# Attention and mixture of experts in one kernel: a new order of the attention's steps, two buffer pairs for the transposed probabilities, and the output's split after the loop

## The chip, the cores and the metric

The kernel runs on one core of a Trainium2 chip. TensorE (PE in the rows) multiplies and transposes, VectorE (DVE) and ScalarE (ACT) move results out of the accumulators (PSUM) and do the softmax and the activations, GpSimd (POOL) scales probabilities and issues the indirect DMAs, and SyncE (SP) issues most other DMAs. The metric is the device time of one launch in microseconds (us). The median of three runs before the change is 592.23 us (591.58 to 592.54).

## The reference

An input of 4 sequences of 512 tokens, 256 wide, is normalised; a latent attention (16 heads) and a mixture of 64 experts both read the normalised rows, and both are added to the input:

```python
xn = _layernorm(x)
# attention: low-rank queries and keys, 64 rotary columns, causal softmax
attn = einsum('bhqd,bhkd->bhqk', q_full, k_full) * scale          # masked
out  = einsum('bhqk,bhkd->bhqd', softmax(attn), v) -> [B, S, H*V] @ w_o
# experts: top 8 of 64 for each token, at most 64 tokens an expert
gate, up = xb @ w_gate[e], xb @ w_up[e]                            # 256 x 96
yb = (silu(gate) * up) @ w_down[e]                                 # 96 x 256
x + out + scatter_add(yb * topk_weight)
```

## The kernel before, in words

A first stage (up to about 200 us) projects keys, queries and routing. Then one loop of 128 units (`UNITS`), written out without a hardware loop, does the attention and the experts together, and a last stage multiplies the attention's result by the output weights and adds everything up.

A unit `g` is one tile of 32 query positions (`t`, 0 to 15) of one sequence, with 8 of the 16 heads (`c = g % 2`). A tile needs `32 * (t + 1)` keys, so `t = 15` is large and `t = 0` small. Two units make a pair `v = g // 2`. For sequences 1 to 3 the pairs go large, small, large, small: 15, 0, 14, 1, 13, 2 and so on to 8, 7. In sequence 0 four large tiles follow each other, then four small ones, and so on (`TORDER`). Beside each unit one of four steps of a pair of experts is done: `f = g % 4`. Step 0 transposes the gathered rows, step 1 makes the gate and up products (L1186), step 2 transposes the activated middle (L1191), step 3 makes the down product (L1196). The four steps hand each other one PSUM bank (bank 7).

Every engine works through its own list in order; semaphores tie the lists together. One unit passes through these steps, each on the engine named:

- TensorE `scores(g)`: two halves of three fp16 products and a mask product (L1134 to L1138), into one of two pairs of banks.
- VectorE `row_max(g)` (L923), ScalarE `exps(g)` (L648), VectorE `recip(g)` (L929), GpSimd `norm(g)` (L459; for the tiles 12 to 15 VectorE does one of the two halves, L934).
- TensorE `probs_t(g)` (L1155): fp32 transposes into banks 4 and 5. VectorE (L940) and ScalarE (L656) copy them into `PT`.
- TensorE `values(v)` (L1166), once for two units: products on 128 x 64 tiles of the array, fp32. The result in bank 6 is split into a high and a low fp16 part by ScalarE (`o_high`, L661) and VectorE (`o_low`, L946).

In iteration `g` of the loop TensorE's list is `experts(g)`, `scores(g + 3)`, in odd iterations `values(g // 2)`, and `probs_t(g + 1)`. VectorE's list is `o_low` (even iterations), `experts(g)`, `row_max(g + 3)`, `recip(g + 2)`, the copy of `g + 1`. For step 1 of an expert pair VectorE's `experts` are four dependent operations after ScalarE's exponential (L671): add, reciprocal, two products (L959 to L965). GpSimd does `norm(g + 2)`, at `g % 4 == 0` the indirect load of the next experts' rows (`fetch`, L449), at `g % 4 == 3` the indirect addition of the finished rows (`add_rows`, L466).

After the loop TensorE makes 16 output tiles of 24 products (`project_out`, L1238) on four banks; SP loads for each tile the input and two sums of the experts once the last `add_rows` has landed; GpSimd adds these (L507, L509), VectorE adds the product (`finish`, L1004), SP stores.

Of the kernel before, what the change touches and what calls it, by code (L numbers as in the profile page):

```python
# [85 lines left out]
def mla_moe_kernel(nc, h, w_q_a, g_q_a, w_q_b, w_kv_a, g_kv_a, w_kv_b, w_o, router_w, w_gate, w_up,  # L86
# [7 lines left out]
    with ExitStack() as ctx:  # L94
# [10 lines left out]
        QW = qreg[:, :].rearrange("p (b t c l k m q) -> p b t c l k m q", b=B, t=NT, c=2, l=2, k=4, m=2)  # L105
        OUTS = qreg[:, :].rearrange("p (r i h l w q) -> p r i h l w q", r=B, i=QB, h=2, l=2, w=HP)
        KT = sb("keys_t", [P, 2, T], F16)
# [89 lines left out]
        at[0] = 0  # L197
        PR = [lot(2 * S).rearrange("p (s k) -> p s k", s=2) for _ in range(4)]
        PT = lot(2 * 2 * S).rearrange("p (c s k) -> p c s k", c=2, s=2)
# [3 lines left out]
        EG, D1, RG, GR, HM = (lot(F) for _ in range(5))  # L203
        HMT = lot(P)
# [13 lines left out]
        at[0] = 0  # L218
        MA, MB, XR, OUT = ([lot(H) for _ in range(4)] for _ in range(4))

        nmax = small[:, 0:8].rearrange("p (g s) -> p g s", s=2)
# [32 lines left out]
        s_pte = [sem(f"s_pte{s}") for s in range(2)]  # L254
        s_pv, s_ohi, s_olo = sem("s_pv"), sem("s_ohi"), sem("s_olo")

# [160 lines left out]
        def _(pool):  # L417
# [35 lines left out]
            def norm(g):  # L453

                _, t, _ = unit(g)
                pool.wait_ge(s_rin, g + 1)
                for s in range(1 if t in DVE_NORM else 2):
                    x = PR[g % 4][:, s, 0:keys(t)]
                    pool.tensor_scalar(x, x, rinv[:, g % 4, s:s + 1], 1.0, ALU.mult, ALU.mult).then_inc(s_nrm[s], 1)  # L459
# [57 lines left out]
        def _(act):  # L517
# [124 lines left out]
            def exps(g):  # L642

                _, t, _ = unit(g)
                n = blocks(t) * P
                act.wait_ge(s_max, g + 1)
                for s in range(2):
                    ins = act.activation(PR[g % 4][:, s, 0:n], bank[:, 2 * (g % 2) + s, 0:n], ACT.Exp,  # L648
                                         bias=nmax[:, g % 4, s:s + 1], accum_out=sums[:, g % 4, s:s + 1])
                ins.then_inc(s_exp, 1)  # L650

            def pt_out(g):
                _, t, c = unit(g)
                n = blocks(t) * P
                act.wait_ge(s_pt[1], g + 1)
                act.activation(PT[:, c, 1, 0:n], bank[:, 5, 0:n], ACT.Copy).then_inc(s_pte[1], 1)  # L656

            def o_high(v):
                b, t, _ = unit(2 * v)
                act.wait_ge(s_pv, v + 1)  # L660
                act.activation(OUTS[:, b // 2, t // 4, b % 2, 0, :, t % 4 * QT:(t % 4 + 1) * QT], heads(bank[:, 6, 0:2 * P], HP),  # L661
                               ACT.Copy).then_inc(s_ohi, 1)
# [43 lines left out]
        def _(dve):  # L706
# [219 lines left out]
            def recip(g):  # L926
# [3 lines left out]
                if t in DVE_NORM:  # L930

                    x = PR[g % 4][:, 1, 0:keys(t)]
# [9 lines left out]
            def o_low(v):  # L942
                b, t, _ = unit(2 * v)
                dve.wait_ge(s_ohi, v + 1)
                o = [OUTS[:, b // 2, t // 4, b % 2, l, :, t % 4 * QT:(t % 4 + 1) * QT] for l in range(2)]
                dve.tensor_tensor(o[1], heads(bank[:, 6, 0:2 * P], HP), o[0], ALU.subtract).then_inc(s_olo, 1)  # L946

            def experts(g):
# [7 lines left out]
                if f == 1:  # L956

                    dve.wait_ge(s_eg, p + 1)
                    dve.tensor_scalar(D1, EG, 1.0, None, ALU.add).then_inc(s_hd, 1)  # L959
                    dve.wait_ge(s_hd, p * 3 + 1)  # L960
                    dve.reciprocal(RG, D1).then_inc(s_hd, 1)
                    dve.wait_ge(s_hd, p * 3 + 2)
                    dve.tensor_tensor(GR, bank[:, 7, 0:F], RG, ALU.mult).then_inc(s_hd, 1)
                    dve.wait_ge(s_hd, p * 3 + 3)
                    dve.tensor_tensor(HM, bank[:, 7, F:2 * F], GR, ALU.mult).then_inc(s_hm, 1)  # L965
                if f == 3:
# [19 lines left out]
            for g in range(UNITS):  # L986
                if g % 2 == 0 and g > 0:
                    o_low(g // 2 - 1)
                experts(g)
                if g + 3 < UNITS:  # L990
# [3 lines left out]
                if g + 1 < UNITS:  # L994
                    pt_out(g + 1)
            o_low(UNITS // 2 - 1)

# [7 lines left out]

            for n in range(4):
                finish(0, n)
            with dve.Fori(1, B) as b:
                for n in range(4):
                    finish(b, n)  # L1010


        @block.tensor
        def _(pe):
# [127 lines left out]
            def probs_t(g):  # L1142
# [3 lines left out]
                for s in range(2):  # L1146
# [7 lines left out]
                    for k in range(blocks(t)):  # L1154
                        ins = pe.transpose(bank[:, 4 + s, k * P:(k + 1) * P], PR[g % 4][:, s, k * P:(k + 1) * P], ident)  # L1155
                    ins.then_inc(s_pt[s], 1)

            def values(v):
# [3 lines left out]

                after(pe, s_olo, v)
                for k in range(blocks(t)):
                    for s in range(2):
                        ins = pe.matmul(bank[64 * s:64 * s + 64, 6, 0:2 * P], V[:, b * QB + k, :],  # L1166
                                        PT[:, :, s, k * P:(k + 1) * P], start=(k == 0), stop=(k == blocks(t) - 1))
                ins.then_inc(s_pv, 1)
# [53 lines left out]
            for g in range(UNITS):  # L1222
                experts(g)
                if g + 3 < UNITS:
                    scores(g + 3)
                if g % 2 == 1:
                    values(g // 2)
                if g + 1 < UNITS:
                    probs_t(g + 1)


            def project_out(b, n):

                after(pe, s_o, b * 4 + n - 3)
                for hp in range(HP):
                    o = [OUTS[:, b // 2, n, b % 2, l, hp, :] for l in range(2)]
                    for k, (x, w) in enumerate(((0, 0), (0, 1), (1, 0))):
# [4 lines left out]
            pe.wait_ge(s_exp, UNITS)  # L1242
            pe.wait_ge(s_olo, UNITS // 2)
            for b in range(B):
# [31 lines left out]
```

## Time and the profile before

| | |
|---|---|
| median of three runs | 592.23 us |
| the profiled execution | 592.17 us, span 590.4 us |
| busy: PE, DVE, ACT, POOL | 544.1, 417.6, 337.7, 325.8 us |
| TensorE's mean granted clock | 0.952 of 2.4 GHz |

The span runs from the first to the last instruction. Matmuls are pipelined and their ends are modelled, so the start of one to the start of the next says more than their busy times. A wait is put down to the instruction that released it.

### The profile page before, as it was taken

Reading aid. Unit: us, or ns where it says so; the run is one execution under the profiler, and the core shown is the slowest. Engines: PE = TensorE matmul, PEld = TensorE weight load, DVE = VectorE, ACT = ScalarE, POOL = GpSimd, SP = SyncE. Lnnn points to the kernel's source line nnn. Section 1 sums busy time; section 2 is a strip of 40 time slices with the busy share of each in tenths; the row PEclk is TensorE's granted clock in tenths of the full one; section 3 lists DMA queues with packets and bytes.
Section 4 is the critical chain, followed back from the end, with each engine's and each line's share of the span. In section 5 each row is a group of like instructions: output and inputs, shape, how many; then the busy total and the mean of one; then the engine's idle time right before and its main releaser. Section 6 shows DMA issues by size and latency. Waiting matters only on the chain.

```text
span 590.4 us, 12483 instructions
## 1 busy us (share of the span) xinstructions
PE 544.1 (92%) x4010; PEld 353.5 (60%) x4010; DVE 417.6 (71%) x1114; ACT 337.7 (57%) x1059; POOL 325.8 (55%) x461
## 2 busy tenths in 40 slices
PE   2979988999899699999999999989999899998995
PEld 2645554555455466566655667556676566766885
DVE  5657745989899686777777777777877777774111
ACT  2765643656667665766656666566666666764000
POOL 0033014988789735666654666546675464764553
PEclk9995557999999999999999999999999999999999
DMA  8995643000000232343432434333343333421764
GB/s 273 210 377 181 115 84 105 2 2 1 0 0 1 14 92 61 83 103 81 101 81 62 104 79 107 77 84 86 75 108 75 98 74 73 105 38 19 226 212 134
DMA packets 76009, 56.11 MB, mean 95 GB/s; under 512 B 28592, under 2 KB 74544, under 8 KB 75696
## 3 DMA queue, kind: packets, MB, share of 16 engines
q1 hardware_dynamic: 68816, 45.51, 27.6%
q0 software_dynamic: 6144, 9.44, 9.3%
q8 instruction: 32, 0.52, 0.4%
q10 hardware_dynamic: 992, 0.43, 0.3%
q14 instruction: 25, 0.20, 0.1%
HBM read 38.86 MB, written 13.34 MB: 88 GB/s over the span
## 4 chain that ended last, share of the span: by engine, by line
PE 49%; DVE 7%; issue 5%; POOL 5%; ACT 1%; DMA 1%; POOLq 0%; SPq 0%; DVEq 0%
PE psum L1166 13%; PE psum L1155 13%; PE psum L1134 5%; PE psum L1136 4%; PE psum L1135 4%; PE psum L1186 4%; DVE small L923 3%; POOL work L507 2%; PE psum L1196 2%; POOL work L509 2%; PE psum L1138 1%; PE psum L1179 1%; DVE work L940 1%; DVE queries L857 1%; DMA first_by_slot<-first_tokens 1%
## 5 line engine op out<-in xcount | busy, mean ns | idle before, releaser
L459 POOL TENSOR_SCALAR work<-work,small 128x32 f32<-128x32 f32 (+15 forms) x224 | 112.5, 515 | 127.5 <-DVE small L929 127.4
L648 ACT ACTIVATE work<-psum,small 128x512 f32<-128x512 f32 (+3 forms) x256 | 133.0, 533 | 3.8 <-DVE small L923 3.0
L656 ACT ACTIVATE work<-psum 128x512 f32<-128x512 f32 (+3 forms) x128 | 57.0, 445 | 109.9 <-PE psum L1155 109.7
L1155 PE MATMUL psum<-constants,work 128*128 128x128 f32 x640 | 97.0, 282 | 0.6 <-DVE work L940 0.3
L923 DVE TENSOR_REDUCE small<-psum 128x2 f32<-128x832 f32 (+15 forms) x128 | 92.0, 718 | 6.9 <-PE psum L1138 6.3
L1166 PE MATMUL psum<-work,values 128*64 128x256 f32 x640 | 83.2, 389 | 9.0 <-DVE work L940 8.9
L1155 PEld LDWEIGHTS psum<-constants,work 128*128 128x128 f32 x640 | 68.0, 141 | 29.3 <-issue 19.4
L1102 PE MATMUL psum<-work 128*128 128x512 f16 x320 | 81.9, 390 | 3.4 <-issue 3.4
L940 DVE COPY work<-psum 128x512 f32<-128x512 f32 (+3 forms) x128 | 61.7, 482 | 22.4 <-PE psum L1155 21.2
L1134 PE MATMUL psum<-keys_t,queries 128*128 128x448 f16 (+15 forms) x256 | 70.6, 281 | 1.7 <-DVE queries L857 1.4
L1136 PE MATMUL psum<-keys_t,queries 128*128 128x448 f16 (+15 forms) x256 | 69.9, 279 | 0.0
L1135 PE MATMUL psum<-keys_t,queries 128*128 128x448 f16 (+15 forms) x256 | 69.9, 279 | 0.0
L621 ACT ACTIVATE work<-psum 128x512 f32<-128x512 f32 x64 | 38.3, 599 | 41.9 <-DVE work L849 40.4
L476 POOL TENSOR_TENSOR work<-work,constants 128x256 f32<-128x256 f32 x64 | 46.7, 729 | 25.6 <-ACT work L621 25.6
L1166 PEld LDWEIGHTS psum<-work,values 128*64 128x64 f32 x640 | 40.3, 136 | 33.3 <-DVE work L940 11.7
L466 POOL DMA_INDIRECT moe_sums<-work,indices x32 | 51.7, 1615 | 7.6 <-issue 5.2
L648 ACT ACTIVATION_READ_ACCUMULATOR work<-psum,small 128x1 f32 x256 | 54.3, 212 | 0.0
L857 DVE TENSOR_TENSOR queries<-psum,queries 128x512 f16<-128x512 f32 (+1 forms) x64 | 43.7, 684 | 12.2 <-ACT queries L626 12.1
L946 DVE TENSOR_TENSOR queries<-psum,queries 128x256 f16<-128x256 f32 x64 | 27.2, 425 | 32.7 <-ACT queries L661 32.7
L1102 PEld LDWEIGHTS psum<-work 128*128 128x128 f16 (+1 forms) x320 | 31.9, 100 | 30.5 <-issue 8.0
L1138 PE MATMUL psum<-causal_mask,identity_bf 128*128 128x32 bf16 (+3 forms) x256 | 49.3, 199 | 0.0
L478 POOL TENSOR_TENSOR work<-work 128x256 f32<-128x256 f32 x64 | 46.5, 726 | 5.0
(140 smaller groups left out, 946.0 us busy)
## 6 DMA issues: line engine op xcount, KB each, us to landing
work<-in_L_ffn_w_gate_dram SPq DMA_DIRECT2D x32, 192.0 KB, 2.5
work<-in_L_ffn_w_up_dram SPq DMA_DIRECT2D x32, 192.0 KB, 2.7
work<-in_L_ffn_w_down_dram SPq DMA_DIRECT2D x32, 192.0 KB, 3.1
moe_sums<-queries SPq DMA_DIRECT2D x1, 4224.0 KB, 16.8
work<-moe_sums SPq DMA_DIRECT2D x32, 128.0 KB, 2.3
queries<-in_L_attn_h_dram SPq DMA_DIRECT2D x4, 512.0 KB, 8.7
queries<-in_L_attn_w_o_dram SPq DMA_DIRECT2D x1, 2048.0 KB, 29.1
token_rows<-work SPq DMA_DIRECT2D x1, 2048.0 KB, 21.6
```

The lines of the kernel that those rows point to most:

```text
L459: pool.tensor_scalar(x, x, rinv[:, g % 4, s:s + 1], 1.0, ALU.mult, ALU.mult).then_inc(s_nrm[s], 1)
L648: ins = act.activation(PR[g % 4][:, s, 0:n], bank[:, 2 * (g % 2) + s, 0:n], ACT.Exp, bias=nmax[:, g % 4, s:s + 1], accum_out=sums[:, g % 4 ...
L656: act.activation(PT[:, c, 1, 0:n], bank[:, 5, 0:n], ACT.Copy).then_inc(s_pte[1], 1)
L923: dve.tensor_reduce(nmax[:, g % 4, :], bank[:, x:x + 2, 0:keys(t)], AX.X, ALU.max, negate=True)\
L940: dve.tensor_copy(PT[:, c, 0, 0:n], bank[:, 4, 0:n]).then_inc(s_pte[0], 1)
L1102: ins = pe.matmul(bank[:, n, :], x, w[c], start=(k == 0), stop=(k == 4))
L1134: pe.matmul(o[:, 0:nk], q[0], k[0], start=True, stop=False)
L1135: pe.matmul(o[:, 0:nk], q[0], k[1], start=False, stop=False)
L1136: pe.matmul(o[:, 0:nk], q[1], k[0], start=False, stop=True)
L1138: ins = pe.matmul(o[:, nk - QT:n], identb[:, :], maskb[:, 0:n - nk + QT], start=False, stop=True, skip_group_check=True)
L1155: ins = pe.transpose(bank[:, 4 + s, k * P:(k + 1) * P], PR[g % 4][:, s, k * P:(k + 1) * P], ident)
L1166: ins = pe.matmul(bank[64 * s:64 * s + 64, 6, 0:2 * P], V[:, b * QB + k, :], PT[:, :, s, k * P:(k + 1) * P], start=(k == 0), stop=(k == bl ...
```

## The change

- TensorE's list in iteration `g` becomes `scores(g + 3)`, `probs_t(g + 1)`, in odd iterations `values(g // 2)`, then `experts(g)`. Value products and, in odd iterations, expert products follow each other.
- ScalarE and VectorE do their part of `experts(g - 1)` in iteration `g`, in the place where `experts(g)` stood.
- `PT` becomes two buffers, taken in turns by the pairs; the copies wait for the value products two pairs back. `PR` becomes three buffers instead of four. The gate's steps on VectorE write in place.
- `o_high` and `o_low` leave the loop. In it ScalarE copies bank 6 as fp32 (`o_out`) into `OF`. After the loop 16 tiles of 128 x 1024 are split: `o_high(j)` on ScalarE, `o_low(j)` on VectorE, the first three before the `finish` steps, `o_low(j + 3)` behind `finish(j)`. `project_out(j)` waits for `o_low(j)`.
- GpSimd's `fetch` moves from `g % 4 == 0` to `g % 4 == 2`; `add_rows` from `g % 4 == 3` to `g % 4 == 0` of the next four.

```diff
 # TensorE
             for g in range(UNITS):
-                experts(g)
                 if g + 3 < UNITS:
                     scores(g + 3)
+                if g + 1 < UNITS:
+                    probs_t(g + 1)
                 if g % 2 == 1:
                     values(g // 2)
-                if g + 1 < UNITS:
-                    probs_t(g + 1)
+                experts(g)
...
             def project_out(b, n):
-                after(pe, s_o, b * 4 + n - 3)
+                j = b * 4 + n
+                after(pe, s_o, j - 3)
+                pe.wait_ge(s_olo, j + 1)
 # VectorE
             for g in range(UNITS):
-                if g % 2 == 0 and g > 0:
-                    o_low(g // 2 - 1)
-                experts(g)
+                if g > 0:
+                    experts(g - 1)
                 if g + 3 < UNITS:
                     row_max(g + 3)
                 if g + 2 < UNITS:
                     recip(g + 2)
                 if g + 1 < UNITS:
                     pt_out(g + 1)
-            o_low(UNITS // 2 - 1)
+            experts(UNITS - 1)
+            for j in range(3):
+                o_low(j)
...
-            for n in range(4):
-                finish(0, n)
-            with dve.Fori(1, B) as b:
-                for n in range(4):
-                    finish(b, n)
+            for j in range(NB):
+                finish(j // 4, j % 4)
+                if j + 3 < NB:
+                    o_low(j + 3)
 # ScalarE
             for g in range(UNITS):
                 if g % 2 == 0 and g > 0:
-                    o_high(g // 2 - 1)
-                experts(g)
+                    o_out(g // 2 - 1)
+                if g > 0:
+                    experts(g - 1)
                 if g + 2 < UNITS:
                     exps(g + 2)
                 if g + 1 < UNITS:
                     pt_out(g + 1)
-            o_high(UNITS // 2 - 1)
+            o_high(0)
+            o_out(UNITS // 2 - 1)
+            for j in range(1, NB):
+                o_high(j)
 # both copies of the transposed probabilities (VectorE's shown)
-                dve.tensor_copy(PT[:, c, 0, 0:n], bank[:, 4, 0:n]).then_inc(s_pte[0], 1)
+                after(dve, s_pv, g // 2 - 1)
+                dve.tensor_copy(PT[g // 2 % 2][:, c, 0, 0:n], bank[:, 4, 0:n]).then_inc(s_pte[0], 1)
+            def o_low(j):
+                b, n = j // 4, j % 4
+                dve.wait_ge(s_ohi, j + 1)
+                o = [OHL[j % 4][:, l, :, :].rearrange("p w (t q) -> p t w q", t=P // QT) for l in range(2)]
+                dve.tensor_tensor(o[1], OF[:, b, n, :, :, :], o[0], ALU.subtract).then_inc(s_olo, 1)
 # GpSimd
                 if g + 2 < UNITS:
                     norm(g + 2)
-                if g % 4 == 0 and 0 < p < PAIRS - 1:
+                if g % 4 == 0 and p > 0:
+                    add_rows((p - 1) % 4, p - 1)
+                if g % 4 == 2 and 0 < p < PAIRS - 1:
                     fetch((p + 1) % 4, p + 1)
-                if g % 4 == 3:
-                    add_rows(p % 4, p)
+            add_rows((PAIRS - 1) % 4, PAIRS - 1)
```

## Rows read from the trace of the kernel before

**Rows 1.** The page's first part: busy time, share of the span, instructions.

```profile
PE 544.1 (92%) x4010; PEld 353.5 (60%) x4010; DVE 417.6 (71%) x1114; ACT 337.7 (57%) x1059; POOL 325.8 (55%) x461
```

**Rows 2.** Busy time by stretch: sequence 0, sequences 1 to 3; PE, PEld, DVE, ACT, POOL.

```profile
206.00:290.00 84.00, 81.45 (x688) 53.12 (x688) 63.70 (x165) 54.81 (x200) 48.02 (x71) 1.00 0.35 84
290.00:541.00 251.00, 241.96 (x2084) 160.00 (x2080) 193.12 (x504) 163.89 (x597) 148.44 (x215) 1.00 0.35 81
```

**Rows 3.** Timeline of TensorE, one period: start, us, operation, count, idle before.

```profile
400.77 0.87 PE L1186 MATMUL psum<-work 128*64 128x192 f32 x8
401.57 0.35 PE L1134 MATMUL psum<-keys_t,queries 128*128 128x416 f16 x1
...
402.69 0.22 PE L1138 MATMUL psum<-causal_mask,identity_bf 128*128 128x128 bf16 x1
402.84 1.95 PE L1166 MATMUL psum<-work,values 128*64 128x256 f32 x16
404.72 0.44 PE L1155 MATMUL psum<-constants,work 128*128 128x128 f32 x2
...
405.10 0.34 PE L1134 MATMUL psum<-keys_t,queries 128*128 128x416 f16 x1
...
406.21 0.22 PE L1138 MATMUL psum<-causal_mask,identity_bf 128*128 128x128 bf16 x1
406.27 0.39 PE L1155 MATMUL psum<-constants,work 128*128 128x128 f32 x2
...
408.29 0.65 PE L1166 MATMUL psum<-work,values 128*64 128x256 f32 x4 [0.45 <-DVE work L940]
408.88 1.09 PE L1155 MATMUL psum<-constants,work 128*128 128x128 f32 x8
...
410.04 0.22 PE L1134 MATMUL psum<-keys_t,queries 128*128 128x128 f16 x1
...
410.43 1.07 PE L1155 MATMUL psum<-constants,work 128*128 128x128 f32 x8
```

**Rows 4.** Timelines of ScalarE, VectorE and GpSimd in the same period.

```profile
401.69 0.25 ACT L671 ACTIVATE work<-psum 128x96 f32<-128x96 f32 x1
...
400.27 0.43 DVE L946 TENSOR_TENSOR queries<-psum,queries 128x256 f16<-128x256 f32 x1 [0.65 <-ACT queries L661]
...
401.97 0.28 DVE L959 TENSOR_SCALAR work<-work 128x96 f32<-128x96 f32 x1
...
403.54 1.02 DVE L923 TENSOR_REDUCE small<-psum 128x2 f32<-128x832 f32 x1
404.47 0.16 DVE L929 RECIPROCAL small<-small 128x2 f32<-128x2 f32 x1
...
407.41 0.15 DVE L929 RECIPROCAL small<-small 128x2 f32<-128x2 f32 x1
...
407.66 0.85 POOL L459 TENSOR_SCALAR work<-work,small 128x416 f32<-128x416 f32 x1 [2.26 <-DVE small L929]
```

**Rows 5.** Groups by line and shape, loop's sequences 1 to 3, tile 8.

```profile
L459 POOL TENSOR_SCALAR work<-work,small 128x288 f32<-128x288 f32 x12 | 5.9, 504 | 6.5 <-DVE small L929 6.5
...
L923 DVE TENSOR_REDUCE small<-psum 128x2 f32<-128x576 f32 x6 | 4.5, 748 | 0.0
```

**Rows 6.** Who waited for whom, whole span: us in total, times, longest.

```profile
PE psum L1166 <- DVE work L940: 8.9, 14, 0.8
```

**Rows 7.** DMA issues: the gathered rows, count, median us to landing.

```profile
work<-token_rows,indices POOLq DMA_INDIRECT x16, 3.1
```

**Rows 8.** The last stage: timelines, and one group of VectorE elsewhere.

```profile
542.22 42.08 PE L1238 MATMUL psum<-w_values_out,queries 128*128 128x256 f16 x384 [1.02 <-DVE queries L946]
...
550.25 0.42 DVE L1004 TENSOR_TENSOR work<-psum,work 128x256 f32<-128x256 f32 x1 [8.18 <-PE psum L1238]
...
584.84 0.42 DVE L1004 TENSOR_TENSOR work<-psum,work 128x256 f32<-128x256 f32 x1 [1.30 <-POOL work L509]
...
L813 DVE TENSOR_TENSOR queries<-values,queries 128x1024 f16<-128x1024 f32 x1 | 1.2, 1207 | 0.0
```

More of the change, by code:

```diff
@@ L197, in mla_moe_kernel @@
         at[0] = 0
-        PR = [lot(2 * S).rearrange("p (s k) -> p s k", s=2) for _ in range(4)]
-        PT = lot(2 * 2 * S).rearrange("p (c s k) -> p c s k", c=2, s=2)
+        PR = [lot(2 * S).rearrange("p (s k) -> p s k", s=2) for _ in range(3)]
+        PT = [lot(2 * 2 * S).rearrange("p (c s k) -> p c s k", c=2, s=2) for _ in range(2)]
         XB = [xb0[:, :], lot(R_W)]
@@ L202, in mla_moe_kernel @@
         XBT = lot(H).rearrange("p (c n) -> p c n", c=NC)
-        EG, D1, RG, GR, HM = (lot(F) for _ in range(5))
+        EG, HM = (lot(F) for _ in range(2))
         HMT = lot(P)
@@ L219, in mla_moe_kernel @@
         MA, MB, XR, OUT = ([lot(H) for _ in range(4)] for _ in range(4))
+        OHL = [KT[:, :, 0:HP * P].rearrange("p l (w q) -> p l w q", w=HP)]
+        OHL += [lot(HP * P).bitcast(F16).rearrange("p (l w q) -> p l w q", l=2, w=HP) for _ in range(3)]
         nmax = small[:, 0:8].rearrange("p (g s) -> p g s", s=2)
@@ L457, in norm @@
                 for s in range(1 if t in DVE_NORM else 2):
-                    x = PR[g % 4][:, s, 0:keys(t)]
+                    x = PR[g % 3][:, s, 0:keys(t)]
                     pool.tensor_scalar(x, x, rinv[:, g % 4, s:s + 1], 1.0, ALU.mult, ALU.mult).then_inc(s_nrm[s], 1)
@@ L655, in pt_out, with o_out, o_high @@
                 act.wait_ge(s_pt[1], g + 1)
-                act.activation(PT[:, c, 1, 0:n], bank[:, 5, 0:n], ACT.Copy).then_inc(s_pte[1], 1)
-            def o_high(v):
+                after(act, s_pv, g // 2 - 1)
+                act.activation(PT[g // 2 % 2][:, c, 1, 0:n], bank[:, 5, 0:n], ACT.Copy).then_inc(s_pte[1], 1)
+            def o_out(v):
                 b, t, _ = unit(2 * v)
                 act.wait_ge(s_pv, v + 1)
-                act.activation(OUTS[:, b // 2, t // 4, b % 2, 0, :, t % 4 * QT:(t % 4 + 1) * QT], heads(bank[:, 6, 0:2 * P], HP),
+                act.activation(OF[:, b, t // 4, t % 4, :, :], heads(bank[:, 6, 0:2 * P], HP), ACT.Copy).then_inc(s_oc, 1)
+            def o_high(j):
+                b, n = j // 4, j % 4
+                if j == 0:
+                    act.wait_ge(s_sc, UNITS)
+                else:
+                    act.wait_ge(s_oc, UNITS // 2)
+                after(act, s_fin, j - 3)
+                act.activation(OHL[j % 4][:, 0, :, :].rearrange("p w (t q) -> p t w q", t=P // QT), OF[:, b, n, :, :, :],
                                ACT.Copy).then_inc(s_ohi, 1)
@@ L930, in recip @@
                 if t in DVE_NORM:
-                    x = PR[g % 4][:, 1, 0:keys(t)]
+                    x = PR[g % 3][:, 1, 0:keys(t)]
                     dve.wait_ge(s_rin, g + 1)
@@ L939, in pt_out @@
                 dve.wait_ge(s_pt[0], g + 1)
-                dve.tensor_copy(PT[:, c, 0, 0:n], bank[:, 4, 0:n]).then_inc(s_pte[0], 1)
[L942 to L946, printed above, removed]
+                after(dve, s_pv, g // 2 - 1)
+                dve.tensor_copy(PT[g // 2 % 2][:, c, 0, 0:n], bank[:, 4, 0:n]).then_inc(s_pte[0], 1)
+            def o_low(j):
+                b, n = j // 4, j % 4
+                dve.wait_ge(s_ohi, j + 1)
+                o = [OHL[j % 4][:, l, :, :].rearrange("p w (t q) -> p t w q", t=P // QT) for l in range(2)]
+                dve.tensor_tensor(o[1], OF[:, b, n, :, :, :], o[0], ALU.subtract).then_inc(s_olo, 1)
             def experts(g):
@@ L1154, in probs_t @@
                     for k in range(blocks(t)):
-                        ins = pe.transpose(bank[:, 4 + s, k * P:(k + 1) * P], PR[g % 4][:, s, k * P:(k + 1) * P], ident)
+                        ins = pe.transpose(bank[:, 4 + s, k * P:(k + 1) * P], PR[g % 3][:, s, k * P:(k + 1) * P], ident)
                     ins.then_inc(s_pt[s], 1)
@@ L1161, in values @@
                     pe.wait_ge(s_pte[s], 2 * v + 2)
-                after(pe, s_olo, v)
+                after(pe, s_oc, v)
                 for k in range(blocks(t)):
@@ L1166, in values @@
                         ins = pe.matmul(bank[64 * s:64 * s + 64, 6, 0:2 * P], V[:, b * QB + k, :],
-                                        PT[:, :, s, k * P:(k + 1) * P], start=(k == 0), stop=(k == blocks(t) - 1))
+                                        PT[v % 2][:, :, s, k * P:(k + 1) * P], start=(k == 0), stop=(k == blocks(t) - 1))
                 ins.then_inc(s_pv, 1)
@@ L1242, in _ @@
             pe.wait_ge(s_exp, UNITS)
-            pe.wait_ge(s_olo, UNITS // 2)
             for b in range(B):
```

16 lines of the change are left out of this document (8 added, 8 removed).

## The prediction, made before the changed kernel was run

> **What bounds the kernel now.** I read the busy table first: TensorE is busy 92% of the span, VectorE 71% [rows 1]. The stretches show where: the loop takes 84 + 251 = 335 us, at the full granted clock throughout, with TensorE at 96% and VectorE at 77% [rows 2]. So the loop goes at TensorE's pace, and its time moves only if TensorE's own work shrinks or its waits grow or vanish. What its work contains shows in the starts of its instructions in one period of four units, that is of one expert pair [rows 3]; which chain could make it wait shows in the other engines' lists in the same period [rows 4].
>
> **What the new order saves on TensorE.** Value products and expert products use 128 x 64 tiles of the array, everything else full ones. Sixteen value products take 1.88 us from start to the next operation's start, four take 0.59 (408.29 to 408.88); so a pair of products takes (1.88 - 0.59) / 6 = 0.215 us, and 0.59 - 2 x 0.215 = 0.16 us is what entering and leaving costs. Before them, the last mask product leaves 0.15 us where the one before transposes leaves 0.06 (406.21 to 406.27): 0.09 more [rows 3]. The sum, 0.25 us, is paid once for the values and once for the expert products in each odd unit; side by side they pay it once. 64 odd units less the edge make 63 x 0.25 = 16 us.
>
> The rows never show value products directly before expert products, so this step is bounded: if it costs nothing, 16 us are saved; if it costs what leaving and entering in place cost, the new neighbours (scores to transposes) save only the 0.09 and a little of the rest, some 6 us. I take 16, because all products of one shape follow each other at 0.215 without a gap [rows 3].
>
> The Trainium skill (TensorEngine Tiling (Array Packing), Key Properties) says that the array drains when the tiling mode changes and not when only the tile does. By it the step is free, which is the 16 us; no run here shows it yet.
>
> The two waits of the old order for the copies of the transposed probabilities, before the value products, add up to 8.9 us [rows 6]; with the weight loads that start late behind them, as before 408.29 [rows 3], I estimate 12 us (bounds 9 and 15). With two `PT` buffers the values stand behind the next transposes, so these waits go: -12.
>
> **What is late next.** The new order takes the cover from another chain. Call the large tiles' scores in unit 4k + 2 S. In the old list step 1 of the experts was followed by scores, value products, transposes, step 2 and then S. In the new list step 1 ends unit 4k + 1, and S follows it at once; then small transposes, step 2, the small scores, and the large transposes of unit 4k + 4. Those wait for their `norm`, so for their `recip`, and in VectorE's list this `recip` stands behind `experts(4k + 1)` (the four gate operations) and behind the maximum of S.
>
> The length of this chain, counted from the start of the scores behind step 1 (401.57): the gate's exponential starts at 401.69, the gate operations at 401.97, and VectorE is free for the maximum at 403.54, so 1.97. The maximum over 832 columns holds VectorE until `recip` starts at 404.47: 0.93. From a `recip` to GpSimd's `norm` 407.41 to 407.66: 0.25. `norm` of 416 keys 0.85. Handing over, 0.10 (as from the end of that `recip`, 407.56, to 407.66). Sum 4.10 us [rows 4].
>
> What TensorE has to do meanwhile: S 1.17 (405.10 to 406.27), two small transposes and step 2 0.36 (404.72 to 405.10, less 0.02), small scores 0.39 (410.04 to 410.43), together 1.92 [rows 3]. It waits 4.10 - 1.92 = 2.2 us, some of it already at step 2, which needs the gate's product.
>
> At the other end of the tiles, 8 with 7, the maximum of 576 columns is 0.75, and GpSimd scales both halves, 2 x 0.50 [rows 5]: 1.97 + 0.66 + 0.25 + 1.01 + 0.10, and the transposes of the second half 0.35, make 4.3. TensorE's work, scaled by columns from [rows 3]: 0.84 + 0.56 + 0.71, and all the large transposes 0.70, make 2.8. Wait: 1.5 us. Largest tiles (15, with a maximum and a `norm` that are longer still) come to 2.4 in the same way. I take a mean of 1.95 for the 24 chains that end in sequences 1 to 3: 47 us.
>
> In sequence 0 neighbours are alike. Four large tiles in a row put 1.4 us more between (transposes 0.9 for 0.27, from 408.88 to 410.04 less step 0; scores 1.17 for 0.39 [rows 3]) and wait about 0.8; middle and small ones stay near 1.5. Seven chains at 1.25: 9 us.
>
> That VectorE does not pass a waiting step shows in `o_low`: it sat idle 0.65 us before 400.27 for ScalarE's part [rows 4], though the short scores whose maximum comes next were done: TensorE was through the eight transposes behind them when step 1 began at 400.77 [rows 3]. So the maximum of S, and `recip` behind it, do wait for the gate. The Trainium skill (TensorE: Matmul & The Clock Gate, Architectural detail) gives VectorE's queue as strictly first in, first out; the row agrees, and this is the rule that speaks against the change.
>
> **The other edits.** `o_low` leaves VectorE's loop (64 x 0.42 us as at 400.27 [rows 4]), which shortens nothing, because in the chain VectorE waits for the gate's exponential before its 1.97 begin; if VectorE were the bound it would be worth 27 us. The in-place gate steps and three `PR` buffers cost nothing: same operations, and the oldest `PR` was transposed two iterations ago; without that cover an `exps` would wait one transposition, under 1 us.
>
> `fetch` two units later: issued behind the late `norm` at 4.2 us from the chain's start, landing 3.1 us later [rows 7], at 7.3; TensorE needs the rows behind the next large transposes, at 4.1 + 0.9 + 0.5 + 0.5 + 0.4 + 0.9 = 7.3 to 7.5 (transposes, values, step 3, scores, transposes). It just fits. Where it doesn't, up to 0.6 us a pair; I put 2 us in all, bounds 0 and 18 (30 pairs at 0.6). Queued behind `fetch` on GpSimd is the next `norm`, due over 1 us after it. SP's slot weights wait for these rows, and the next expert weights are queued behind them; both are used at least four units later, hidden. `add_rows` moves behind a `norm` that comes after its rows are ready: nothing, and 1.6 us of GpSimd that was issued before anyway.
>
> **The end.** The last step 3 now stands behind the last value products (1.0 us), and with it the last `add_rows`, for which SP's loads wait: +1.0. Then `project_out(3)` needs `o_low(3)`, which stands behind `finish(0)`, and that waited for GpSimd until 550.25. `o_low` is a 128 x 1024 subtraction, 1.2 us as the nearest one [rows 8]. So it starts at 550.25 + 0.42 + 1.21 = 551.9, not at 542.22 + 3 x 2.63 = 550.1: +1.8, and the next tile some 0.4. TensorE's end before, 584.30, was 0.5 ahead of the last `finish` at 584.84 [rows 8], so about +1.8 shows. The last unit's gate step has no scores to hide it, +0.7. Together +3.5 us. The high halves on ScalarE run beside, idle there; gone, they would add one copy, about a microsecond.
>
> **The sum.** -16 - 12 + 47 + 9 + 2 + 3.5 = +33.5 us. The profiled execution took 592.17 us, the median is 592.23, so nothing is to be shifted: 626 us. The gate chain may start a little earlier against a slower period than rows of the fast one say, so I take 624.
>
> **The rivals.**
> - *The cover suffices* (faster). The chain from the gate would have to end within TensorE's work, or cost less than what is saved: break-even is (16 + 12 - 5.5) / 31 = 0.7 us a period against my 56 / 31 = 1.8. Then only the savings count: 592 - 16 - 12 + 3.5 = 568, or 580 if the old waits come back elsewhere. For it: VectorE loses 27 us, and its busy share is only 77% [rows 2]. Against it: the chain is made of durations that the rows show one by one. Chance 0.12 (a partial case, 581 to 591, is in it).
> - *Near balance*, 591 to 593: 0.02.
> - *The chain and the late rows* (slower still): step 0 waits for `fetch` in each pair, since the slack is 0 to 0.2 us; 30 x 0.6 = 18 us, 642. For it: the sum of 7.3 against 7.3 to 7.5. Chance 0.10.
> - *The change doesn't save what it says*: a step from values to expert products costs as a change of tiles does. Then 6 us are saved, not 16: 634. Chance 0.08.
> - *The granted clock falls* to 1.2 GHz because TensorE idles in each period. Waits of 0.8 us left it at 1.00 [rows 2, 6]; two of 1 to 2 us aren't shown in the loop. Each period so run, with some 9.5 us of work, would cost 9.5 more: over 660 if a tenth of them did. Chance 0.03.
> - My forecast, 612 to 635: 0.65.
>
> **Numbers.** 624 us. The forecast's own range, by mean waits of 1.35 to 2.1 a period (592 - 22.5 + 31 times that), is 612 to 635; with the two slower cases up to 640 and part of the faster one's edge, 604 to 640 leaves out about 2 in 10. 0.2% (1.2 us) is about what a measurement tells from no change here. Faster 0.12, same 0.02, slower 0.86.
>
> **What would show it.** Right: TensorE's step 2 (the single transpose) idle about 0.5 us behind a gate operation of VectorE, and the large transposes behind it idle over 1 us behind GpSimd's scaling, once a period; no wait of value products for copies; value products followed by expert products at 0.21 us; periods of some 11.5 us instead of 10.5 (251 / 24 [rows 2]); in the last stage a gap before `project_out(3)`. Wrong: periods of 10 us or less, with the large transposes starting right behind the small scores; or step 0 waiting for a DMA; or a granted clock below 1.00 in the loop.

## The result, and the profile after

The changed kernel takes 635.3 us (median of 4 runs, 633.52 to 638.93); the kernel before, on the same chip, 591.93 (591.58 to 592.54). The ratio is 1.0732 (1.0707 to 1.0757): 43 us slower. Forecast were 624 us and 604 to 640. The profiled execution of the changed kernel took 638.93 us, 3.6 above the median, with a span of 637.1 us; before, 592.17 and 590.4. What follows accounts for the 46.7 us between the two spans.

The page's first part and its clock row, changed kernel; they answer to [rows 1]:

```profile
PE 555.4 (87%) x4010; PEld 365.2 (57%) x4010; DVE 410.9 (64%) x1066; ACT 372.8 (59%) x1075; POOL 332.8 (52%) x461
...
PEclk9985559999999899999898999898999889999899
```

No engine became the bound: VectorE has less to do than before, and the share of every engine but ScalarE fell. TensorE's busy time grew by 11 us with the same 4010 instructions, and the clock row has eights where the loop is. The stretches (sequence 0's old window, the rest of the loop, the last stage; PE, PEld, DVE, ACT, POOL, then the granted clock), which answer to [rows 2]:

```profile
206.00:290.00 84.00, 75.33 (x630) 50.67 (x631) 52.02 (x137) 52.70 (x180) 43.10 (x65) 0.98 0.30 72
290.00:586.00 296.00, 257.59 (x2135) 173.18 (x2136) 177.38 (x467) 184.52 (x616) 149.92 (x222) 0.97 0.31 72
586.00:637.00 51.00, 44.57 (x391) 38.43 (x386) 27.26 (x33) 16.29 (x17) 35.07 (x33) 0.97 0.58 168
```

TensorE is busy 87% of the loop's larger stretch (257.59 of 296) where it was 96%. So it waits. For whom, the view of waits says (us in total, times, longest):

```profile
DVE work L978 <- ACT work L685: 50.8, 32, 2.0
...
PEld psum L1174 <- POOL work L462: 39.5, 61, 1.8
...
PE psum L1174 <- POOL work L462: 25.6, 27, 1.7
...
PE psum L1210 <- DVE work L984: 15.3, 28, 1.3
```

Transposes (L1174) wait for GpSimd's `norm` (L462), step 2 (L1210) for the gate's last product on VectorE (L984), and VectorE itself sits before the gate's first operation (L978) for ScalarE's exponential, 32 times. The value products no longer wait for copies: [rows 6] has no successor in this view (only three of their weight loads wait, 0.9 us in all). One period on TensorE, two starts of the next, and the chain beside the first, timelines of the changed kernel, for [rows 3] and [rows 4]:

```profile
413.73 1.95 PE L1185 MATMUL psum<-work,values 128*64 128x256 f32 x16
415.50 0.82 PE L1205 MATMUL psum<-work 128*64 128x192 f32 x8
416.25 0.36 PE L1153 MATMUL psum<-keys_t,queries 128*128 128x448 f16 x1
...
417.49 0.40 PE L1174 MATMUL psum<-constants,work 128*128 128x128 f32 x2
418.29 0.31 PE L1210 MATMUL psum<-constants,work 128*96 128x128 f32 x1 [0.40 <-DVE work L984]
418.44 0.21 PE L1153 MATMUL psum<-keys_t,queries 128*128 128x96 f16 x1
...
420.35 1.09 PE L1174 MATMUL psum<-constants,work 128*128 128x128 f32 x8 [1.43 <-POOL work L462]
...
427.91 0.35 PE L1153 MATMUL psum<-keys_t,queries 128*128 128x416 f16 x1
...
431.89 1.73 PE L1174 MATMUL psum<-constants,work 128*128 128x128 f32 x8 [1.26 <-POOL work L462]
...
416.37 0.25 ACT L685 ACTIVATE work<-psum 128x96 f32<-128x96 f32 x1 [0.27 <-PE psum L1205]
...
416.65 0.21 DVE L978 TENSOR_SCALAR work<-work 128x96 f32<-128x96 f32 x1 [1.71 <-ACT work L685]
416.90 0.75 DVE L980 RECIPROCAL work<-work 128x96 f32<-128x96 f32 x1
...
418.15 1.08 DVE L941 TENSOR_REDUCE small<-psum 128x2 f32<-128x896 f32 x1
419.15 0.15 DVE L947 RECIPROCAL small<-small 128x2 f32<-128x2 f32 x1
...
419.40 0.90 POOL L462 TENSOR_SCALAR work<-work,small 128x448 f32<-128x448 f32 x1 [3.92 <-DVE small L947]
```

Read it from 416.25, the start of the scores behind step 1. Gate from 416.65 to 418.15, then the maximum of those scores, which stood ready, then `recip` at 419.15, GpSimd's scaling 419.40 to 420.30, transposes at 420.35: 4.10 us, for a maximum of 896 columns and a scaling of 448 keys. The period behind it has the sizes of the forecast's chain, 832 and 416; there it took 3.98 us (427.91 to 431.89), where the forecast had 4.10.

To see what the waits cost in all, I summed TensorE's steps over the loop: from the last start of one kind of block to the first start of the next, in us. The columns from x1 on are experiments below.

```
step (over the loop)          before  after   x1     x2     x3     x9    x10    x11    x12
mask product -> transposes      4.2   38.2   35.4   25.7   24.5   48.7   29.8   17.4   18.6
mask product -> values         17.7    0      0      0      0      0      0      0      0
transposes -> step 2            4.5   24.0    5.0   28.2   68.9    5.4    7.7    7.8   10.5
transposes -> step 0            3.5    8.3    8.6    3.9   12.3    8.6    8.3    4.6    4.6
at 1.2 GHz                      0     23.9    0      6.8   68.3    6.8    0      0      0
whole loop                    334.0  380.1  349.9  352.6  427.3  371.6  352.8  327.6  331.9
loop's end to the span's end   49.5   50.8   51.8   51.0   50.8   50.8   50.7   50.8   51.1
```

Nearly all of the 46.7 us is in the loop (46.1). The loop is counted from the first scores of unit 2 to TensorE's last start in it, which is a value product before and the last step 3 after.

### The profile page after: what moved, and what is told of

The parts are those of the page before. It is cut to its first block, busy times and chain, and to the rows that moved or that the text cites. A ratio compares the mean times of both kernels' runs of the same rounds, so it can differ in the third digit from the quotient of the medians.

```text
span 637.1 us, 12692 instructions
## 1 busy us (share of the span) xinstructions
PE 555.4 (87%) x4010; PEld 365.2 (57%) x4010; DVE 410.9 (64%) x1066; ACT 372.8 (59%) x1075; POOL 332.8 (52%) x461
## 4 chain that ended last, share of the span: by engine, by line
issue 25%; PE 22%; POOL 15%; DVE 5%; DMA 4%; ACT 0%; POOLq 0%; SPq 0%; DVEq 0%
POOL work L462 10%; PE psum L1259 6%; PE psum L1174 5%; POOL moe_sums L469 3%; PE psum L1185 3%; PE psum L1153 2%; DMA work<-token_rows,indices 2%; PE psum L1154 2%; PE psum L1155 2%; DMA expert_rows<-token_rows,indices 1%; PE psum L1215 1%; POOL expert_rows L452 1%; PE psum L1198 1%; DVE small L941 1%; POOL work L452 1%
## 5 line engine op out<-in xcount | busy, mean ns | idle before, releaser
L462 POOL TENSOR_SCALAR work<-work,small 128x32 f32<-128x32 f32 (+15 forms) x224 | 113.2, 538 | 175.2 <-DVE small L947 173.6
L652 ACT ACTIVATE work<-psum,small 128x512 f32<-128x512 f32 (+3 forms) x256 | 132.4, 526 | 6.5 <-DVE small L941 6.0
L1174 PE MATMUL psum<-constants,work 128*128 128x128 f32 x640 | 104.3, 291 | 28.2 <-POOL work L462 25.6
L1174 PEld LDWEIGHTS psum<-constants,work 128*128 128x128 f32 x640 | 71.7, 147 | 44.1 <-POOL work L462 39.5
L1185 PE MATMUL psum<-work,values 128*64 128x256 f32 x640 | 85.9, 399 | 0.0
L1121 PE MATMUL psum<-work 128*128 128x512 f16 x320 | 80.5, 385 | 3.5 <-issue 3.5
L1153 PE MATMUL psum<-keys_t,queries 128*128 128x448 f16 (+15 forms) x256 | 71.4, 284 | 1.4 <-DVE queries L875 1.4
L1154 PE MATMUL psum<-keys_t,queries 128*128 128x448 f16 (+15 forms) x256 | 70.8, 282 | 0.0
L1155 PE MATMUL psum<-keys_t,queries 128*128 128x448 f16 (+15 forms) x256 | 70.7, 281 | 0.0
L479 POOL TENSOR_TENSOR work<-work,constants 128x256 f32<-128x256 f32 x64 | 46.7, 730 | 24.2 <-ACT work L625 24.2
L469 POOL DMA_INDIRECT moe_sums<-work,indices x32 | 51.8, 1620 | 10.7 <-issue 5.7
L666 ACT ACTIVATE queries<-psum 128x256 f32<-128x256 f32 x64 | 24.6, 384 | 53.3 <-PE psum L1185 52.9
L652 ACT ACTIVATION_READ_ACCUMULATOR work<-psum,small 128x1 f32 x256 | 52.6, 205 | 0.0
```

Of the source, the lines that this page charges most:

```text
L469: pool.indirect_dma_start(moe_d, bass.IndirectOffsetOnAxis(idx[:, 2 * q + 1:2 * q + 2], 0), Y[q % 2], None, bounds_check=2 * MROWS - 1, co ...
L652: ins = act.activation(PR[g % 3][:, s, 0:n], bank[:, 2 * (g % 2) + s, 0:n], ACT.Exp, bias=nmax[:, g % 4, s:s + 1], accum_out=sums[:, g % 4 ...
L1121: ins = pe.matmul(bank[:, n, :], x, w[c], start=(k == 0), stop=(k == 4))
L1153: pe.matmul(o[:, 0:nk], q[0], k[0], start=True, stop=False)
L1154: pe.matmul(o[:, 0:nk], q[0], k[1], start=False, stop=False)
L1155: pe.matmul(o[:, 0:nk], q[1], k[0], start=False, stop=True)
```

## The experiments

All ratios are to the kernel before, with their 95% intervals, run on the same chip.

**The gate's reciprocal left out (x1).** The experts' activation is then a product with 1 + exp(-x) instead of its reciprocal; everything else is the changed kernel.

```diff
-                    dve.reciprocal(EG, EG).then_inc(s_hd, 1)
-                    dve.wait_ge(s_hd, p * 3 + 2)
```

> The changed kernel without the reciprocal among the gate's four operations on VectorE (the gate is multiplied by 1 + exp(-gate) instead of divided by it, so the experts' part of the output is another one). Theory (the chain from step 1 through VectorE's list sets the waits): the chain gets 0.79 us shorter in each of 31 periods, so 24 us less and fewer stretches at the lower clock, 600 to 612 us; TensorE's waits before step 2 and before the large transposes shrink by that much together. Rival (the waits come from late rows or from the copies of the transposed probabilities): 631 to 636 us, the waits as they were.

609.87 us, 1.0289 (1.0265 to 1.0314). VectorE is busy 64% of the changed kernel's span; were its work hidden behind TensorE's, leaving out 32 reciprocals of 0.75 us (24 us) would change nothing, but 25 us came off. The wait at step 2 is gone (5.0 in the table), the wait at the large transposes stays: the maximum and the scaling still follow the gate. Waits for the gate chain fell from 49.4 to 27.6 us (steps of the table less 8.3 and 4.5 for the same steps without waits), 0.70 us for each of 31 chains. And the loop ran wholly at 2.4 GHz.

**`recip` first on VectorE (x3), and `exps` first on ScalarE as well (x2).** In even iterations `recip(g + 2)`, and in x2 also `exps(g + 2)`, stand ahead of the expert step.

```diff
 # VectorE
+                if g + 2 < UNITS and g % 2 == 0:
+                    recip(g + 2)
                 if g > 0:
                     experts(g - 1)
                 if g + 3 < UNITS:
                     row_max(g + 3)
-                if g + 2 < UNITS:
+                if g + 2 < UNITS and g % 2 == 1:
                     recip(g + 2)
 # ScalarE, x2 alone
+                if g + 2 < UNITS and g % 2 == 0:
+                    exps(g + 2)
                 if g % 2 == 0 and g > 0:
                     o_out(g // 2 - 1)
                 if g > 0:
                     experts(g - 1)
-                if g + 2 < UNITS:
+                if g + 2 < UNITS and g % 2 == 1:
                     exps(g + 2)
```

> As the run before, but only VectorE's list is changed: recip first in even iterations, ScalarE's list as in the changed kernel. Theory (both in-order lists matter): the large tile's exponentials still stand behind the gate's exponential on ScalarE, the reciprocal waits for them until about 1.9 us behind step 1, and now the gate waits behind the reciprocal: the wait moves from the transposes to step 2 and stays as long in sum, 625 to 645 us. Rival (VectorE's list alone makes the wait): as the run before, 585 to 600 us.

> The changed kernel with recip first in VectorE's list and exps first in ScalarE's, in even iterations only. Theory: the reciprocal of the large tile no longer stands behind the gate, so the waits of the large transposes behind GpSimd's scaling in unit 4k + 3 go; the wait of step 2 for the gate stays (0.5 to 0.7 us a period), and part of a new one comes at the second large tile, whose maximum still stands behind the gate (about 0.7 us for tiles 12 to 15). 585 to 600 us, clock back at 1.00 in the loop. Rival (TensorE's new order itself puts the transposes too near to their scores): over 620 us.

x3: 686.13 us, 1.1573 (1.1527 to 1.162), slower than expected. x2: 611.35 us, 1.0311 (1.0282 to 1.0339), a gain of 24 us on the changed kernel, but not the 585 to 600 expected. The waits of x3 and then of x2:

```profile
DVE small L947 <- ACT work L652: 164.4, 92, 3.6
...
PE psum L1212 <- DVE work L984: 60.1, 32, 2.4
```

```profile
PE psum L1214 <- DVE work L986: 19.6, 31, 1.7
...
PE psum L1178 <- DVE work L961: 13.4, 25, 1.0
```

In x3 VectorE stands in `recip` until ScalarE's exponentials (L652) end, and the gate stands behind it: the wait moved to step 2 (L1212), 32 times up to 2.4 us. With it came 68 us at 1.2 GHz, which the expectation hadn't. In x2 the wait for GpSimd is gone, and two others are there: step 2 behind the gate that now starts after `recip`, and the large transposes (L1178) behind VectorE's copy of the transposes before (L961), which still stands behind gate and maximum. So the theory that one chain holds everything was too simple: whatever stands behind the gate in the list inherits its wait. The two steps of the gate chain together kept 41.1 us of waits, of 49.4; most of x2's gain came in other steps (transposes among themselves 8.5 us less, step 0 and within it 5.5 less) and in fewer stretches at 1.2 GHz.

**The late split alone (x4).** The kernel before, with `o_out`, `o_high(j)` and `o_low(j)` of the change and nothing else of it but a place for one of the buffers.

```diff
 # VectorE, the kernel before
             for g in range(UNITS):
-                if g % 2 == 0 and g > 0:
-                    o_low(g // 2 - 1)
                 experts(g)
...
-            o_low(UNITS // 2 - 1)
+            for j in range(3):
+                o_low(j)
```

> The kernel before with only the late output split (ScalarE copies bank 6 as fp32 in the loop, high and low parts are made after it; the fourth buffer lies in expert weights that are used up). Theory: VectorE loses 27 us of work that was on no chain, the loop stays within 3 us, the last stage gains a gap of about 2 us before its fourth tile: 589 to 595 us. Rival (VectorE's load bounds the loop): under 580 us. Rival (the late split is what makes the change slow): over 605 us.

592.87 us, 1.0011 (1.0 to 1.0023). The loop took 333.94 us against 333.99, and what follows it 1.0 us more. So taking 27 us from VectorE's loop gives nothing in the old order, and the loss of the change isn't in this part.

**The fetch one unit earlier (x6), and four `o_low` ahead of the last stage (x8).** Both on the changed kernel.

```diff
 # GpSimd, x6
-                if g % 4 == 2 and 0 < p < PAIRS - 1:
+                if g % 4 == 1 and 0 < p < PAIRS - 1:
                     fetch((p + 1) % 4, p + 1)
 # VectorE, x8
-            for j in range(3):
+            for j in range(4):
                 o_low(j)
```

> The changed kernel with fetch one unit earlier on GpSimd (at g % 4 == 1 instead of 2). Theory: step 0 no longer waits for the gathered rows (TensorE's time from the transposes to step 0 was 4.8 us longer in all than before); the gate's chain stays, so most of that time appears as other waits at best partly: 628 to 635 us. Rival (late rows set the pace of each period): under 620 us.

> The changed kernel with four low halves ahead of the finish steps instead of three. Theory: the gap before the fourth output tile (2.2 us, and its 24 products at the lower clock, 2.2 more) goes, the last stage ends 2 to 4 us earlier, the loop is as it was: 630 to 634 us. Rival (the last stage goes at the pace of SP's loads and GpSimd's sums): no change, 635.

x6: 633.77 us, 1.0722 (1.067 to 1.0774); the step to step 0 fell from 8.3 to 3.8 us, so those 4.5 were waits for rows; the interval doesn't tell its time from the changed kernel's. x8: 637.68 us, 1.0751 (1.0708 to 1.0794): not the 2 to 4 us expected. TensorE's gap before the fourth output tile, 2.01 us in the changed kernel, is gone, but from the loop's end to the span's end it takes 51.5 us against 50.8. That fits the rival, that the last stage goes at the pace of loads and GpSimd's sums.

**The gate in two pieces (x9), ScalarE's copies (x10), the exponentials first once more (x11).** Each builds on the one before, from x2. In x9 VectorE does the add and the reciprocal, then maximum, `recip` and copy, and the two products last; TensorE takes step 2 one unit later, beside step 3. In x10 ScalarE also makes the copy that stood behind the gate on VectorE (and four `o_low` go ahead); VectorE's edits for that are left out below. x11 puts `exps` ahead of ScalarE's expert step at `g % 4 == 3` too.

```diff
 # VectorE, x9
-                    experts(g - 1)
+                    experts(g - 1, 1)
...
+                if g % 4 == 2:
+                    experts(g - 1, 2)
 # TensorE, x9
+                if g % 4 == 3:
+                    experts(g - 1)
                 if g % 2 == 1:
                     values(g // 2)
-                experts(g)
+                if g % 4 != 2:
+                    experts(g)
 # ScalarE, x10
+                if g % 4 == 3:
+                    act.activation(PT[g // 2 % 2][:, c, 0, 0:n], bank[:, 4, 0:n], ACT.Copy).then_inc(s_pte[0], 1)
 # ScalarE, x11
-                if g + 2 < UNITS and g % 2 == 0:
+                if g + 2 < UNITS and (g % 2 == 0 or g % 4 == 3):
                     exps(g + 2)
```

> The kernel with recip and exps first in even iterations, and besides: of the gate's four operations only the sum and the reciprocal stand ahead of the maximum, the two products behind the copy of the transposed probabilities; step 2 stands behind the large transposes of the next unit. Theory (what is behind the gate in VectorE's list waits, the copy too): the large transposes wait only for that copy, 0.3 to 0.9 us a period instead of the two waits of together 1.4 us, 580 to 595 us, clock 1.00. Rival (each wait that is taken away returns at the next transposes in full): 605 to 612 us.

> As the run before, with both copies of that unit's transposed probabilities on ScalarE (it is idle there), and four low halves ahead of the finish steps. Theory: the copy no longer stands behind the maximum, TensorE's waits nearly vanish, the loop is short of the one before the change by the 13 us that the neighbouring products save: 570 to 585 us. Rival (the distance from the second large scores to their transposes is too short for maximum, exponentials and scaling, whatever the lists' order): 588 to 600 us.

> The kernel of x10_scalar_copies with one more step moved: at the fourth unit of each sequence too ScalarE takes the exponentials ahead of its expert step (before, it did so in the units with an even number only). Theory (every moved wait is paid again by whatever stands behind the waiting instruction in its engine's list): in x10 the exponentials of the second large tile stood behind ScalarE's copy for the late expert step and ran about 1 us after their row maximum was ready, and the scores and the transposes behind them waited about 1.06 and 1.05 us; 32 sequences x 0.9 to 1.0 us = 29 to 32 us less than 612.9, so 580 to 590, which is faster than the kernel before (592). Rival: the expert chain is now itself the limit, and ScalarE's copy for the late step, put behind the exponentials, makes the last expert step wait 0.6 to 1.2 us instead: 600 to 615, no gain.

x9: 630.9 us, 1.0654 (1.0618 to 1.069). x10: 612.86 us, 1.0356 (1.0319 to 1.0392). Both missed, by 36 and 28 us. Waits of x9, then ScalarE's, VectorE's and TensorE's timelines of x10:

```profile
ACT work L688 <- PE psum L1217: 58.4, 32, 2.7
...
PE psum L1181 <- DVE work L961: 34.2, 45, 1.6
```

```profile
405.78 0.27 ACT L690 ACTIVATE work<-psum 96x128 f32<-96x128 f32 x1 [1.27 <-PE psum L1219]
405.96 0.67 ACT L652 ACTIVATE work<-psum,small 128x512 f32<-128x512 f32 x1
...
403.83 1.09 DVE L945 TENSOR_REDUCE small<-psum 128x2 f32<-128x896 f32 x1
...
407.44 0.22 PE L1162 MATMUL psum<-keys_t,queries 128*128 128x96 f16 x1 [0.68 <-ACT work L652]
```

Step 2 was late by design now, and ScalarE's copy of it (L688, in x10 L690) waited at the head of ScalarE's list. The maximum was there at 404.92 (403.83 and 1.09), the exponentials behind that copy began at 405.96, and scores waited for the bank that they read. By the sums of the table's kind, the scores behind step 3 came 10.8 us later in all than in x1 (20.4 against 9.6), in x9 as in x10. What stands behind a waiting instruction waits with it; now it was so in ScalarE's list. x11, which changes that one place, takes 586.77 us, 0.9904 (0.9884 to 0.9925), 26 us less than x10 and 5.9 less than the kernel before on its chip (592.62). In x11 the scores behind step 3 take 9.6 us again, and the price that the rival named came in small: step 3 behind the values takes 11.8 us over the loop where it took 6.7, 0.16 a period. A stretch of x11 and a period on TensorE:

```profile
290.00:373.00 83.00, 80.64 (x709) 55.29 (x709) 55.09 (x147) 59.59 (x214) 50.38 (x73) 1.00 0.37 88
```

```profile
395.18 1.07 PE L1183 MATMUL psum<-constants,work 128*128 128x128 f32 x8 [0.15 <-DVE work L963]
...
404.43 0.65 PE L1224 MATMUL psum<-work 96*64 96x256 f32 x4 [0.28 <-ACT work L690]
405.64 1.06 PE L1183 MATMUL psum<-constants,work 128*128 128x128 f32 x8
```

The large transposes come every 10.46 us (405.64 - 395.18), with waits of 0.15 and 0.28 in this one; TensorE is busy 97% (80.64 of 83), at the full clock. Of the three the theory was right only at the end; how much of a period each list would take from the next was misjudged twice.

**The fetch earlier on top of that (x12).** The edit of x6 on x11.

> The kernel of x11_exps_first_again with the fetch of the expert's rows issued one unit earlier, as in x6. In x10 the step from the transposes to the first expert step took 8.35 us over the loop against 3.49 before, so 4.8 us were waits for fetched rows. Theory (these waits are on the path also when the gate is not): 4 to 5 us less than x11, and a little more if x11 has a shorter period than x10. Rival (the gate chain is still what sets the period, and hides these waits as in x6): within 1.5 us of x11.

591.09 us, 0.9977 (0.9965 to 0.999): 4.3 us slower than x11, against both theories. In x11 the step to step 0 had already fallen to 4.6 without any edit of `fetch`, so there was nothing left to take; and on GpSimd the fetch now stands ahead of a `norm` that is due. Timelines of GpSimd and VectorE, x12, then x11:

```profile
403.00 1.12 POOL L452 DMA_INDIRECT work<-token_rows,indices  x1 [0.17 <-issue]
404.17 0.65 POOL L462 TENSOR_SCALAR work<-work,small 128x416 f32<-128x416 f32 x1
...
403.51 0.17 DVE L951 RECIPROCAL small<-small 128x2 f32<-128x2 f32 x1 [1.26 <-ACT work L652]
403.71 0.59 DVE L956 TENSOR_SCALAR work<-work,small 128x416 f32<-128x416 f32 x1
404.23 0.20 DVE L982 TENSOR_SCALAR work<-work 128x96 f32<-128x96 f32 x1
```

```profile
400.49 0.89 POOL L462 TENSOR_SCALAR work<-work,small 128x416 f32<-128x416 f32 x1 [0.93 <-DVE small L951]
401.54 1.12 POOL L452 DMA_INDIRECT work<-token_rows,indices  x1 [0.16 <-issue]
...
400.23 0.17 DVE L951 RECIPROCAL small<-small 128x2 f32<-128x2 f32 x1 [1.25 <-ACT work L652]
400.43 0.43 DVE L956 TENSOR_SCALAR work<-work,small 128x416 f32<-128x416 f32 x1
400.78 0.20 DVE L982 TENSOR_SCALAR work<-work 128x96 f32<-128x96 f32 x1
```

In x11 the scaling starts 0.09 us after its `recip` (400.23 and 0.17), in x12 0.49 after it (403.51 and 0.17). It is shorter there, 0.65 us for 0.89, so it ends only 0.16 later, counted from `recip`. VectorE's scaling of the other half takes 0.59 us beside the fetch for 0.43, so the gate behind it (L982) starts 0.17 later too. The table has the loss where these two lead: 2.7 us at step 2 and 1.2 before transposes. That this is the whole 4.3 us is argued, not tested.

## Why the prediction was right, point by point

The direction and the mechanism held, and the time lies in the stated range. It lies there partly by luck: 635.3 is the upper edge of the forecast's own 612 to 635, which was widened to 640 for late rows and for a saving that fails, while what brought the time up there was in good part the clock. Two of the signs that were to show it wrong came as well, both small: step 0 waited for a DMA, and the clock fell below 1.00 in the loop. The terms, forecast against the profiled executions:

| term | forecast | measured |
|---|---|---|
| saving by side-by-side products, and old waits | -28 | -25 |
| gate chain | +56 | +49.4 |
| fetched rows | +2 | +6.4 |
| end | +3.5 | +1.3 |
| clock, and other steps | 0 | about +15 |

- **Saving.** Values to step 1's products took 6.7 us for 32, 0.209 each, in every run of the new order; to step 3's it was 6.7 in x1. So going from the one product to the other costs nothing here: the rival that it would cost is out. The Trainium skill (TensorEngine Tiling (Array Packing), Key Properties) has it so for a change of the tile that is not one of the tiling mode. The steps that the order changes (between mask products, transposes, values and expert products, within steps 1 and 3, and from step 3 to scores) take 100.7 us before; those that stand in their place, without waits and at the full clock (from x1, and from before where x1 still waits), 75.7: -25. The old waits were 8.4 of it (17.7 less 62 steps of 0.15), just under the bounds of 9 to 15; the remaining 16.6 are the 16.
- **Gate chain.** (24.0 - 4.5) + (38.2 - 8.3) = 49.4 us, where 8.3 is 126 transitions at the 0.066 of before; 1.6 us a chain against 1.8 forecast. Before step 2 and before the large transposes, at GpSimd, as the forecast said; x1 and x2 show that the gate's place in the lists makes it. The rival that the cover suffices needed under 0.7 a chain.
- **VectorE's load.** That the loop's `o_low` is worth nothing is what x4 shows, for the old order.
- **Fetched rows.** 4.8 us before step 0 and 1.6 between its two transposes, within the bounds of 0 to 18. The rival with a wait in each pair came in part: 0.2 a pair instead of 0.6.
- **The end.** Too dear by some 2 us. Its first part came: the last `add_rows` starts 1.76 us behind TensorE's last start in the loop (588.04 - 586.28), before 0.74 (541.56 - 540.82). The gap before `project_out(3)` came too, 2.01 us, but hardly lengthened the end: the last stage waited for loads and sums anyhow (x8). The forecast had `finish(0)` wait for GpSimd until 550.25, where its row names TensorE; GpSimd's second addition ran to 550.15 (549.43 and 0.72), so the forecast was right in that.
- **The step that failed: the granted clock.** I gave it 0.03, because waits of 0.8 us had left it at 1.00. Its price was mis-worked besides: 9.5 us in a tenth of 31 periods makes 29 us, so 653 and not over 660. Seven stretches of the loop, 24 us in all, ran at 1.2 GHz. The first of them, from 206.9, opens the loop: TensorE's waits just ahead of it, 1.25 and 1.42 us, are there before the change too (1.24 and 1.41), where the clock stayed at 1.00, so it isn't shown to come from the gate chain. In the steps that wait for nothing (value to value, within step 3, among scores and the like) and between transposes, the changed kernel's loop takes 10.7 us more than that of x1, which stays at 2.4 GHz; the transposes among them (3.9) hold some waits too. So 7 to 11 of the 15 us are the clock; the other 4 to 8 lie in several steps and are not traced further. With this term the sum would have been 631 to 635. Two stretches of the changed kernel, of which the second holds one of the seven:

```profile
420.35:424.00 3.65, 3.65 (x35) 2.94 (x36) 2.68 (x8) 2.23 (x9) 2.32 (x4) 1.00 0.16 45
431.80:435.40 3.60, 3.51 (x16) 2.11 (x16) 1.29 (x4) 1.78 (x7) 1.77 (x3) 0.55 0.17 46
```

Both follow a wait for `norm`, of 1.43 and of 1.26 us, and x1, with waits for `norm` of up to 1.6 us, stayed at 1.00 throughout. Which waits cost the clock is not settled by these runs.

## What to carry to other kernels

When a step is moved in one engine's list, go through the list of every other engine for what now stands behind a wait: the lists of VectorE, ScalarE and TensorE had to be mended here, one after the other, before the new order paid 1%. A busy share says nothing of this: VectorE was at 64% and its 0.75 us reciprocal cost nearly its full length in every period. Waits on TensorE can have a second price: this loop was at 1.00, and with waits of up to 1.7 us it ran 24 of its 380 us at 1.2 GHz; in x1, with waits of up to 1.6 us, it ran none. A loop that gets such waits must be costed at both clocks.

## What the runs showed of the hardware

GpSimd's additions in the last stage take 0.72 or 0.73 us, all 32 of the kernel before among them, but 1.59 beside a VectorE subtraction with both inputs in SBUF. Timelines of the changed kernel:

```profile
600.33 1.32 DVE L965 TENSOR_TENSOR keys_t<-queries,keys_t 128x1024 f16<-128x1024 f32 x1
...
599.84 0.73 POOL L511 TENSOR_TENSOR work<-work 128x256 f32<-128x256 f32 x1
600.64 1.59 POOL L513 TENSOR_TENSOR work<-work 128x256 f32<-128x256 f32 x1
```

The addition that started before the subtraction was not slowed; the one that started inside it ended 0.58 us after it (602.23 against 601.65). The Trainium skill (SBUF — State Buffer, Who interferes with whom) says that a VectorE instruction with two SBUF inputs contends with a GpSimd instruction that reads SBUF, and that the port pair which they share is an exclusive lock. The rows agree for the second addition; for the first only in part, as the subtraction took 1.32 us where one without an addition at its start took 1.22 (597.23), while the two overlapped by 0.24. The same may stand behind `norm`: beside VectorE's scaling of the other half, which starts a little earlier, 416 keys take 0.89 us (x11, 400.49), and 0.65 where only its start overlaps (x12, 404.17). In the kernel before, 384 keys, of which VectorE scales no half, take 0.587 us in the mean and 416, of which it scales one, 0.855. That was not tried by itself.
